# Keeping the first MLP layer's sums on chip between the two passes of a batch-normed MLP

### Which function is being tuned?

```python
agg = jnp.einsum('nm,bmd->bnd', A_hat, features)
x = agg.reshape(-1, d)
h = jax.nn.relu(_batchnorm(x @ W1.T + b1, g1, be1))   # 128 -> 256
out = h @ W2.T + b2                                   # 256 -> 128
out = _batchnorm(out, g2, be2)
...
x = _layernorm(x + _L1_gnn_ref(x, L1_gnn_W, adj))            # attention
x = _layernorm(x + _L2_gnn_ref(x, adj, L2_gnn_W1, ...))      # the lines above
```

### What does the change do?

The sums of the first layer are copied by ScalarE out of their banks in the attention stage: half 0 into `x_all`, half 1 into a new array `first_all` of 64 KB per partition. The copy of the aggregated sums into `x_all` is dropped. VectorE takes the statistics from the copies in SBUF, and TensorE's banks come free with the copy. In the second pass ScalarE applies batch norm and ReLU to the kept sums; splitting and first layer are gone. The second layer's sums go back to `x_all` by VectorE, after their statistics from the bank, where ScalarE did it before.

```diff
+        first_all = sb("first_all", B * P)
...
+        def first_cols(m, g):
+            if m == 0:
+                return xcols(g)
...
+            return first_all[:, bass.ds(g * GC, GC)]
...  ScalarE, attention stage
-                    copy(xcols(g), home("aggregate")).then_inc(agg_kept, 1)
+                if what == "first":
+                    act.wait_ge(w1_sums, g * 2 + part + 1)
+                    copy(first_cols(part, g), home("first", part)).then_inc(first_kept[part], 1)
...
-            ("turned", 0, 0), ("values", 0, 1), ("probT", 0, 2), ("probT", 1, 2), ("exp", 1, 2),
-            ("aggregated", 0, 4), ("probT", 2, 2), ("keys", 0, 0)], do, pairs=4)
+            ("turned", 0, 0), ("values", 0, 1), ("first", 1, 6), ("probT", 0, 2), ("probT", 1, 2), ("exp", 1, 2),
+            ("first", 0, 5), ("aggregated", 0, 4), ("probT", 2, 2), ("keys", 0, 0)], do, pairs=4)
...  ScalarE, second pass
+                wait_if(act, w2_sums, g - 1)
                 for m in range(2):
-                    act.wait_ge(w1b_sums, g * 2 + m + 1)
-                    wait_if(act, w2_sums, g - 1)
-                    nc.scalar.activation(hid_f[u][m], banks[:, 2 * u + m, :], ACT.Relu, bias=bn_work[:, 14 + m:15 + m],
+                    nc.scalar.activation(hid_f[u][m], first_cols(m, g), ACT.Relu, bias=bn_work[:, 14 + m:15 + m],
                                          scale=bn_work[:, 10 + m:11 + m]).then_inc(hid_kept, 1)
-            def second_sums(i, u):
-                act.wait_ge(w2_sums, g + 1)
-                copy(xcols(g), banks[:, 4 + u, :]).then_inc(z_kept, 1)
...  VectorE, attention stage
-                    dve.wait_ge(agg_kept, g + 1)
+                    dve.wait_ge(agg_hi, g + 1)
                     nc.vector.tensor_tensor(agg_r[place][1], home("aggregate"), f32(agg_r[place][0]), ALU.subtract)\
...
-                    dve.wait_ge(w1_sums, g * 2 + part + 1)
+                    dve.wait_ge(first_kept[part], g + 1)
-                    nc.vector.bn_stats(dst, home("first", part)).then_inc(bn1_done, 1)
+                    nc.vector.bn_stats(dst, first_cols(part, g)).then_inc(bn1_done, 1)
...  VectorE, second pass (agg_parts and second_stats are gone)
+            def second_sums(i, u):
+                g = i * 2 + u
+                dve.wait_ge(w2_sums, g + 1)
...
+                nc.vector.bn_stats(dst, banks[:, 4 + u, :]).then_inc(bn2_done, 1)
+                nc.vector.tensor_copy(xcols(g), banks[:, 4 + u, :]).then_inc(z_kept, 1)
...  TensorE: a bank of the first layer is free once first_kept[half] has counted its copy (was bn1_done)
+                    if user == "first":
+                        pe.wait_ge(first_kept[half], before + 1)
+                        return
...  TensorE, second pass
-            def first_again(i, u):
-                g = i * 2 + u
-                pe.wait_ge(aggb_lo, g + 1)
-                for m in range(2):
-                    wait_if(pe, hid_kept, (g - 2) * 2 + m + 1)
-                    mm3(pe, banks[:, 2 * u + m, :], cut(w1_r, m * P, (m + 1) * P), agg_r[u]).then_inc(w1b_sums, 1)
...
-                first_again(i, 1)
-                second_layer(i, 0)
-                first_again(i + 1, 0)
-                second_layer(i, 1)
+            for u in range(2):
+                second_layer(0, u)
+            with pe.Fori(1, GROUPS // 2) as i:
+                for u in range(2):
+                    second_layer(i, u)
```

More of the change, by code:

```diff
@@ L547, in gnn_stack @@
         late_hi, late_lo = sem("late_hi"), sem("late_lo")
-        agg_sums, agg_kept, agg_hi, agg_lo = (sem("agg_sums"),
-                                                            sem("agg_kept"), sem("agg_hi"), sem("agg_lo"))
-        w1_sums, bn1_done = sem("w1_sums"), sem("bn1_done")
+        agg_sums, agg_hi, agg_lo = sem("agg_sums"), sem("agg_hi"), sem("agg_lo")
+        w1_sums, first_kept, bn1_done = sem("w1_sums"), [sem("first_kept_0"), sem("first_kept_1")], sem("bn1_done")
         bn_work_done, bn_var, bn_rstd = sem("bn_work_done"), sem("bn_var"), sem("bn_rstd")
-        aggb_hi, aggb_lo, w1b_sums, hid_kept = sem("aggb_hi"), sem("aggb_lo"), sem("w1b_sums"), sem("hid_kept")
+        hid_kept = sem("hid_kept")
         w2_sums, z_kept, bn2_done = sem("w2_sums"), sem("z_kept"), sem("bn2_done")
@@ L571, in xcols @@
             return xs_all[:, bass.ds(g * n, n)]
+        def first_cols(m, g):
+            if m == 0:
+                return xcols(g)
+            if isinstance(g, int):
+                return first_all[:, g * GC:(g + 1) * GC]
+            return first_all[:, bass.ds(g * GC, GC)]
         def batches_of(unit):
@@ L902, in hidden @@
                 g = i * 2 + u
+                wait_if(act, w2_sums, g - 1)
                 for m in range(2):
-                    act.wait_ge(w1b_sums, g * 2 + m + 1)
-                    wait_if(act, w2_sums, g - 1)
-                    nc.scalar.activation(hid_f[u][m], banks[:, 2 * u + m, :], ACT.Relu, bias=bn_work[:, 14 + m:15 + m],
+                    nc.scalar.activation(hid_f[u][m], first_cols(m, g), ACT.Relu, bias=bn_work[:, 14 + m:15 + m],
                                          scale=bn_work[:, 10 + m:11 + m]).then_inc(hid_kept, 1)
-            def second_sums(i, u):
-                g = i * 2 + u
-                act.wait_ge(w2_sums, g + 1)
-                copy(xcols(g), banks[:, 4 + u, :]).then_inc(z_kept, 1)
[L915 to L927, removed]
+            for u in range(2):
+                hidden(0, u)
+            with act.Fori(1, GROUPS // 2) as i:
+                for u in range(2):
+                    hidden(i, u)
             act.wait_ge(bn_work_done, 11)
@@ L1178, in _ @@
               .then_inc(bn_work_done, 1)
-            def agg_parts(i, u):
+            def second_sums(i, u):
                 g = i * 2 + u
[L1183 to L1190, removed]
+                dve.wait_ge(w2_sums, g + 1)
                 at = g * 6
                 dst = bn2_stats[:, at:at + 6] if isinstance(at, int) else bn2_stats[:, bass.ds(at, 6)]
[L1193 to L1208, removed]
+                nc.vector.bn_stats(dst, banks[:, 4 + u, :]).then_inc(bn2_done, 1)
+                nc.vector.tensor_copy(xcols(g), banks[:, 4 + u, :]).then_inc(z_kept, 1)
+            with dve.Fori(0, GROUPS // 2) as i:
+                for u in range(2):
+                    second_sums(i, u)
             dve.wait_ge(bn2_done, GROUPS)
@@ L1400, in _ @@
             DRAINED = {"turn": (xT_kept, 1), "keys": (k_kept, 1), "aggregate": (agg_lo, 1), "queries": (q_kept, 1),
-                       "values": (v_kept, 1), "back": (y_made, 1), "probT": (probT_kept, GB), "first": (bn1_done, 2),
+                       "values": (v_kept, 1), "back": (y_made, 1), "probT": (probT_kept, GB),
                        "attend": (att_kept, 1)}
@@ L1511, in second_layer @@
                 ins.then_inc(w2_sums, 1)
[L1513 to L1519, removed]
-                first_again(i, 1)
-                second_layer(i, 0)
-                first_again(i + 1, 0)
-                second_layer(i, 1)
-            first_again(last_pair, 1)
-            second_layer(last_pair, 0)
-            second_layer(last_pair, 1)
+            for u in range(2):
+                second_layer(0, u)
+            with pe.Fori(1, GROUPS // 2) as i:
+                for u in range(2):
+                    second_layer(i, u)
             pe.wait_ge(bn2_done, GROUPS)
```

### What did one profiled run look like?

How to read it: one execution, slowest core, us unless ns; L and a number is a source line. 1 busy time by engine, 2 the same in 40 slices (tenths; PEclk the granted TensorE clock), 3 DMA queues, 4 the chain that set the end, 5 groups by cost and what they waited for, 6 DMA issues and landing times.

```text
span 1471.6 us, 28043 instructions
## 1 busy us (share of the span) xinstructions
PE 1373.1 (93%) x9268; PEld 1095.2 (74%) x9268; DVE 1113.8 (76%) x2527; ACT 1002.0 (68%) x1923; POOL 321.4 (22%) x620
## 2 busy tenths in 40 slices
PE   5999999999999999999768999999997799799997
PEld 5889889988988898899555777777775455455553
DVE  3577877877787788778548999999998455677775
ACT  3677477657747765776337888888886466477776
POOL 0011111112111121121113343344333000122232
PEclk9899899999999999999799999999999899899999
DMA  3000100010010001001000000000000000122221
GB/s 110 1 1 3 43 1 1 15 30 1 1 30 15 1 16 30 1 1 32 1 0 8 31 22 21 29 21 21 21 29 23 22 0 0 37 87 91 89 90 51
DMA packets 19520, 37.65 MB, mean 26 GB/s; under 512 B 3312, under 2 KB 4848, under 8 KB 19312
## 3 DMA queue, kind: packets, MB, share of 16 engines
q1 hardware_dynamic: 19440, 36.60, 7.6%
HBM read 19.81 MB, written 16.78 MB: 25 GB/s over the span
## 4 chain that ended last, share of the span: by engine, by line
PE 76%; DVE 14%; ACT 6%; issue 2%; POOL 1%; DMA 0%; SPq 0%; ACTq 0%; DVEq 0%; POOLq 0%
PE banks L406 13%; PE banks L407 13%; PE banks L408 13%; PE banks L1542 6%; PE banks L1549 6%; PE banks L1460 4%; PE banks L1509 4%; ACT early_scratch L827 3%; PE banks L1440 2%; PE banks L1454 2%; DVE x_all L521 2%; PE banks L1472 2%; PE banks L1433 2%; PE banks L1436 2%; PE banks L1484 2%
## 5 line engine op out<-in xcount | busy, mean ns | idle before, releaser
L406 PE MATMUL banks<-early_rounded 128*128 128x256 f32 (+3 forms) x1424 | 456.7, 321 | 42.0 <-DVE early_rounded L1048 26.5
L407 PE MATMUL banks<-early_rounded 128*128 128x256 f32 (+3 forms) x1424 | 454.9, 319 | 0.0
L408 PE MATMUL banks<-early_rounded 128*128 128x256 f32 (+3 forms) x1424 | 454.1, 319 | 0.0
L827 ACT ACTIVATE early_scratch<-banks,consts 128x256 f32<-128x256 f32 (+2 forms) x624 | 309.4, 566 | 107.9 <-PE banks L408 100.3
L406 PEld LDWEIGHTS banks<-early_rounded 128*128 128x128 f32 x1424 | 280.8, 197 | 64.3 <-issue 26.4
L407 PEld LDWEIGHTS banks<-early_rounded 128*128 128x128 f32 x1424 | 280.6, 197 | 15.3
L408 PEld LDWEIGHTS banks<-early_rounded 128*128 128x128 f32 x1424 | 280.8, 197 | 13.9
L682 POOL CAST early_rounded<-early_scratch 128x512 fp32r<-128x512 f32 (+2 forms) x160 | 89.0, 569 | 538.5 <-DVE early_scratch L1043 538.5
L782 ACT ACTIVATE attention_scratch<-banks 128x512 f32<-128x512 f32 x256 | 142.6, 595 | 67.7 <-PE banks L1460 49.7
L834 ACT ACTIVATE early_scratch<-early_scratch 128x512 f32<-128x512 f32 (+2 forms) x176 | 86.5, 518 | 56.2 <-DVE early_scratch L1034 44.5
L1043 DVE TENSOR_TENSOR early_scratch<-early_scratch 128x512 f32<-128x512 f32 (+2 forms) x176 | 92.0, 542 | 40.4 <-ACT early_scratch L834 36.6
(11 more groups left out here) (155 smaller groups left out, 2417.1 us busy)
## 6 DMA issues: line engine op xcount, KB each, us to landing
early_scratch<-in_x_dram SPq DMA_DIRECT2D x16, 512.0 KB, 3.6
x_away<-attention_scratch SPq DMA_DIRECT2D x32, 256.0 KB, 2.0
late_scratch<-x_away SPq DMA_DIRECT2D x32, 256.0 KB, 2.7
out_dram<-late_scratch SPq DMA_DIRECT2D x32, 256.0 KB, 2.0
x_all<-in_WihT_dram SPq DMA_DIRECT2D x1, 1024.0 KB, 8.4
x_all<-in_WhhT_dram SPq DMA_DIRECT2D x1, 768.0 KB, 8.9
wqkv<-in_Wqkv_dram SPq DMA_DIRECT2D x1, 192.0 KB, 8.6
kept_scratch<-in_W_dram SPq DMA_DIRECT2D x1, 192.0 KB, 2.4
```

The costliest lines, as they stand in the source:

```text
L406: pe.matmul(out, wt[0], mv[0], start=start, stop=False)
L407: pe.matmul(out, wt[1], mv[0], start=False, stop=False)
L408: return pe.matmul(out, wt[0], mv[1], start=False, stop=stop)
L827: nc.scalar.activation(gate_f[lane][gate][:, 0:cols], bank(bank_set("lstm", n, unit), gate)[:, 0:cols], ACT.Tanh if gate == G else ACT.Sig ...
```

### How long did it take before?

| | us |
|---|---|
| time, median of 3 runs (lowest to highest) | 1471.83 (1471.47 to 1475.05) |
| profiled execution, span | 1471.6 |
| TensorE (PE) busy | 1373.1 (93%) |
| VectorE (DVE) busy | 1113.8 (76%) |
| ScalarE (ACT) busy | 1002.0 (68%) |
| GpSimd (POOL) busy | 321.4 (22%) |

### What did the forecast say?

TensorE was taken to set the second pass's pace before and after the change. 1471.8 - 45 (first layer) - 5 (earlier start) + 2 (half clock) + 7 (attention stage) = 1431 us, between 1419 and 1449.

### Did it help?

Run time went up by 0.96%.

The changed kernel took 1485.74 us (median of 4 runs, 1483.48 to 1488.54), the kernel before 1471.65 us on the same chip: a ratio of 1.0096 with a 95% interval of [1.0078, 1.0113]. It became slower by 14 us, where 41 us less were forecast.

What follows compares the result with a forecast made beforehand.

Steps and rivals of the forecast that it cites:

- The terms of the second pass: Second pass: 45 us less without the repeated first layer, 5 us less by starting sooner, 2 us back for half clock.
- removing the repeated first layer: Second pass: TensorE keeps 1.72 of 3.12 us a group and still sets the pace; 32 x 1.40 = 45 us less.
- an earlier start: Second pass: second layer begins near 1154.6 instead of 1159.44, without splitting and two first layers before it; 4.8 us less.
- a start at half clock: Second pass: TensorE, just idle, runs its first group or two at half clock, giving back about 2 us.
- let TensorE set the pace: Second pass: TensorE's 1.72 us a group exceeds ScalarE's 1.55 and VectorE's 1.38 us, all double-buffered.
- the attention stage's price: Attention stage: ScalarE's 0.6 us more per group mostly hidden; 0.15 us a group, 5 us, plus 2 us at its end.
- 2 us at the stage's end: End of the attention stage: an allowance of 2 us on top of the 5 us for its groups.
- The rival that was named: New copies ahead of ones TensorE awaits: period +1.2 us (38 us); second pass 2.2 us a group (15 us); near 1484 us.
- The chance of 0.03 for slower: Whole kernel: chances of 0.95 for faster, 0.02 for within 0.3% and 0.03 for slower.

### Why was the prediction wrong?

The cause is a circle of waits that the change closed in the attention stage. A round of the stage's loop came to 13.24 us instead of 11.18 us; over the stage's 31 rounds, of which the first four did not change, that is 54.0 us, and the second pass gave back only 42.6 us.

**The terms of the second pass held, but for 5 us.** The forecast took 45 us off by removing the repeated first layer, 5 us by an earlier start, and gave 2 us back for a start at half clock: 48 us less. Measured from the first aggregation to the end of the second layer it was 106.2 us before and 63.6 us after, 42.6 us less. The earlier start came as forecast: the aggregation began at 1204.66 and the second layer at 1209.20 us, 4.5 us apart instead of 9.3 us. TensorE did run at half clock in the beginning: after 5.9 us without work it was granted 0.50 (1.2 GHz) from 1209.2 to 1211 us, and 1.00 (2.4 GHz) from 1213 us on. The missing 5 us are mostly two smaller misses. The forecast counted two of the 32 repeated first layers twice, since those of the first two groups ran before the second layer began and are part of the earlier start: 2 x 1.40 = 2.8 us. And a group took 1.78 us and not 1.72, 32 x 0.06 = 1.9 us: the forecast let TensorE set the pace because everything is double-buffered, but the two banks of the second layer came back a little too late. VectorE's statistics and copy hold a bank for 1.29 us, TensorE's next weight load comes 0.14 us after the copy, and VectorE starts on the new sums 2.14 us after that: 3.57 us for the way round of one bank, 1.78 us a group with two. This is read from the trace; more banks were not tried. ScalarE does not set this pace: four pairs of ReLU buffers instead of two left it at 1.78 us, and ScalarE still waited for TensorE.

**The step that failed is the attention stage's price.** The forecast counted ScalarE's spare time (83% busy, 0.6 us more work in 11.2 us) and allowed 0.15 us a round for all of it, 5 us; with 2 us at the stage's end, which measured 3.4 us. As a price of the load that was right: with the same two extra copies in the same places, fed from constants in SBUF and awaited by nobody, the round was 11.32 us and the kernel 1472.79 us, level with 1474.33 us for the kernel before. What cost the time was a wait that the forecast named (banks come free behind a copy, statistics wait for it) and put at next to nothing: where in ScalarE's order the copies stand and who waits for them. The change gave two jobs that VectorE had done right behind TensorE, reading the sums and freeing their banks, to an engine that reaches them later in its fixed list: 1.4 us after the end of the products of half 1, where VectorE had started 0.16 us after it. TensorE then stood 1.3 us a round before that bank.

**Three ways round, and the longest sets the round.** All start at ScalarE's copy of half 1 and end at its next layer norm, from which ScalarE's list leads to the next copy of half 1. In the table "a round later" means that VectorE takes those statistics in its next round, and "earlier" that ScalarE's copy stands further up in its list.

| waits left in the attention stage | round, us | kernel, us |
|---|---|---|
| as changed | 13.24 | 1485 |
| statistics of half 1 a round later | 13.24 | 1485 |
| statistics of half 0 a round later | 12.46 | 1465 |
| both statistics a round later | 12.37 | 1462 |
| copy of half 1 earlier by two copies (1.08 us) | 12.21 | 1461 |
| both statistics later and copy earlier | 11.40 | 1434 |
| copies there, awaited by nobody (second pass as before) | 11.32 | 1473 |
| kernel before | 11.18 | 1472 |

The longest goes over bank 4: TensorE's transpose of the probabilities waits for the copy, ScalarE's next copies and `exp` for the transpose, the copy of half 0 for those, VectorE's statistics of half 0 for that copy, and behind them in VectorE's order its layer-norm statistics, which GpSimd and ScalarE's norm need. Moving the statistics of half 0 out of it takes 0.78 us off the round. Moving those of half 1 alone takes nothing off, since theirs is not the longest way; it becomes the longest, at 12.46 us, once the other is gone. The bank's own way, without any statistics, is 12.37 us, and putting the copy 1.08 us earlier takes 0.97 us off that. The two remedies nearly add up: alone they take 0.87 and 1.03 us off, and 13.24 - 0.87 - 1.03 = 11.34 us; together they left 11.40 us.

The Trainium skill, "PSUM — Partial Sum Buffer", section "PSUM bank collisions raise a hardware error", says that two engines may not use one bank in the same 32 partitions at once, not even if both only read. So statistics from the bank beside ScalarE's copy, which would have spared VectorE's waits, are not open; no run here shows such a collision, and the form was not tried.

**The rival that was named came close, with the right place and too low a price.** The forecast's way to a slower kernel had both copies ahead of others that TensorE awaits, at 1.2 us a round, the copies' own length, and a second pass of 2.2 us a group, 1484 us in all. The time fits by chance: the second pass took 1.78 us a group and the round grew by 2.06 us. A copy that stands in a circle costs more than its length, because everything that is queued ahead of it on its engine stands in the circle with it. The chance of 0.03 for slower was far too low for a change that put a third engine into two handovers of a stage in which three engines had 1%, 5% and 17% of slack.

**What stays open.** The 0.2 us of a round between 11.40 and 11.18 us were not separated: ScalarE's load alone cost 0.14 us with the copies awaited by nobody, and TensorE still waited 0.24 us a round for bank 4 (2.4 us in ten rounds). That the two banks set the second pass's 1.78 us a group was not tested by a run. The idealised split of TensorE's bank wait from everything else, a copy of half 1 that has a bank to itself, was not tried: all eight banks are in use.

### What carries over to other kernels?

Spare time on an engine prices a new step only if nobody awaits it. When work moves from one in-order queue to another, follow each consumer of the moved step from there to the next round's start of the same queue and add up the time: if the path comes back to the engine within one round, the longest such sum is the new period, whatever the busy shares are. The cheap remedy is in the lists: let a reader take the copy one round later where data allow it, and place a copy that frees a bank directly behind the product's end. Here a copy that came too early held up what stood behind it (1454.24 us), and the two remedies in the right places turned a loss of 1% into a gain of 2.5%, at 1433.79 us.

### What did the runs show of the hardware?

- The batch-norm statistics of 128x512 took VectorE 0.694 us from SBUF and 0.699 us from a bank; taking them from the copy was no gain for VectorE.
- ScalarE's ReLU of 128x512 took 0.80 to 0.81 us from SBUF and 0.776 us from a bank. The forecast had put both at 0.78 us.
- By the trace of the second pass one bank's way round can set the pace although there are two: with 1.29 us of reading by VectorE in a way round of 3.57 us, a group took 1.78 us where TensorE needed 1.72 us.
- A wait can be hidden behind another: taking one away (15.0 us of VectorE's idle time) moved it to the next semaphore in the same queue (from 5.8 to 19.8 us) and changed the time by nothing.
